# The all-zero row test of an attention kernel, moved from ScalarE to GpSimd and VectorE, with the orders of all engines laid out anew

## The chip, the cores and the metric

The kernel runs on one core of a Trainium2 chip. A core has TensorE (matrix products into PSUM), VectorE, ScalarE, GpSimd and SyncE, which issues DMAs. The engines run side by side, each through its own instructions in order, and meet at semaphores. The metric is device microseconds of one execution, from launch to end. Profiles come from one more execution; their times are counted from its first instruction.

## What is computed

32 independent graphs of 256 nodes with 384 features, each with a 256x256 adjacency. Stage one is attention with 12 heads of 32 columns; stage two is two layers of a graph network with masked exponentials. Both end with a residual and a layer norm.

```python
# attention: spatial_encoding and edge_encoding are both adj
scores = jnp.einsum('bqhd,bkhd->bhqk', q, k) * scale + bias        # bias = 2 * adj
row_nonzero = jnp.any(scores != 0, axis=-1, keepdims=True)
scores = jnp.where(row_nonzero, scores, -jnp.inf)
p = jnp.nan_to_num(jax.nn.softmax(scores, axis=-1))
out = jnp.einsum('bhqk,bkhd->bqhd', p, v).reshape(b, n, h) @ Wo.T + bo
# graph layer, twice
u = u_left * adj_tri + u_left * diag_mask + u_right * jnp.swapaxes(adj_tri, 1, 2)
e = jnp.exp(u) * adj
attention = e / (jnp.sum(e, axis=2, keepdims=True) + 1e-10)
h = relu(layer_norm(attention @ (h @ W_lin.T + b_lin)))
```

The test is the second line: a row of scores that is zero throughout must give zero, not the mean of V.

## The kernel before

A graph is processed in four stages, N, A, B and C, and a turn of the main loop works on up to four graphs at once, one in each stage, so that every engine always has independent work. All products are fp32 products made of fp32r parts: a value is split into a high part, which ScalarE writes as it empties PSUM (`..._hi`), and a low part, which VectorE gets by subtracting the high one (`..._lo`), and three products of parts are added in PSUM.

The work is cut into steps. XT turns x; QK makes queries and keys of four heads, whose parts SyncE restacks by DMA; V makes the values; S h makes the scores of head h; T h turns the exponentials; PV h multiplies them by V; N, R and OV make and apply the row factors of four heads; H splits the result; O is the output product, LN its norm. Of the graph layer l, ht turns h, m 0 to 2 and lin are products, u makes the logits, e the masked exponentials, ctx the weighted sum, z (zc for the second layer) its norm. AT and keep prepare the adjacency masks and the residual; affine, residual and store end a graph.

The order of the steps on each engine is a list for that engine, in `ORDERS` (L276 to L311); a step on an engine is the part of it that this engine does. PSUM has eight banks; `A_BANK` gives those of the attention steps, the others take banks 5 to 7 in turn, and a step that writes a bank waits until the last reader of its previous user is done (`bank_free`). So the order on TensorE, VectorE's pace and the bank table act together.

The test in the kernel before. In step S, VectorE writes the negated scores of both halves of the rows to `prob` and the row minimum of the negated scores to `nmax` (L1011). ScalarE then goes over `prob` twice. The first pass takes absolute values and sums them into `asum`; what it writes to `junk` is not used (L808). The second is the exponential with its sum in `esum`, in place (L813). In step N, VectorE inverts `esum` and multiplies it by `asum != 0` (L1019, L1022). An accumulated sum costs a second short instruction, an accumulator read.

Lines that the text returns to: L617 TensorE turns exponentials; L607 TensorE scores; L630 and L633 TensorE products of the high and low part of the turned exponentials with V; L825 ScalarE and L1037 VectorE split them (`pt_hi`, `pt_lo`); L998 VectorE low part of V; L1085 VectorE low part of m; L933 to L942 VectorE factors of z; L1106 and L1112 VectorE halves and low part of u and e; L1137 to L1147 VectorE residual; L1192 GpSimd low part of the heads (`ho_lo`); L1199 GpSimd standard deviation; L1204 GpSimd keep; L1209 GpSimd mask of e; L1215 and L1217 GpSimd affine.

Of the kernel before, what the change touches and what calls it, by code (L numbers as in the profile page):

```python
# [21 lines left out]
def adj_resnorm_kernel(nc, x, adj, Wq, Wk, Wv, bv, Wo, bo, Wl, Wr, Wlin, b_lin, ln_a, ln_b, out):  # L22
# [27 lines left out]
    with ExitStack() as ctx:  # L50
# [35 lines left out]
        junk = sb("junk", [P, NT, N], mybir.dt.bfloat16)  # L86
# [6 lines left out]
        rstd_a = sb("rstd_a", [P, NT])  # L93
# [28 lines left out]
        den = sb("den", [P, NT])  # L122
        std_b = sb("std_b", [P, NT])
        sden = sb("sden", [P, NT])
        zfac = sb("zfac", [P, NT])
        zoff = sb("zoff", [P, NT])
# [71 lines left out]
        s_abs = sem("scores_abs_summed")  # L198
# [1051 lines left out]
```

## Time and profile before

| | us |
|---|---|
| median of 3 runs | 2176.73 (2175.99 to 2177.95) |
| the profiled execution | 2177.7 |
| its span, first to last instruction | 2175.9 |
| TensorE busy | 2043.6 (94%) |
| VectorE busy | 1605.5 (74%) |
| ScalarE busy | 1578.1 (73%) |
| GpSimd busy | 457.0 (21%) |
| mean granted TensorE clock | 0.984 |

The three runs lie within 0.1% of each other. The span is what the windows and the timeline divide up; the 1.8 us between it and the time of the execution lie around it. A busy share says how much of the span an engine worked, not whether it was waited for, and TensorE's rows overlap, since a matmul starts before the one ahead of it has ended.

### The profile page before, as it was taken

How to read it: one execution, taken by the hardware profiler on the slowest of the kernel's cores; microseconds unless marked ns; L12 is line 12 of the kernel's file. 1: busy time of each engine (PE TensorE's matmuls, PEld its weight loads, DVE VectorE, ACT ScalarE, POOL GpSimd, SP SyncE). 2: the span in 40 equal slices, each digit the busy share in tenths (PEclk: the TensorE clock that was granted, in tenths of full speed). 3: DMA queues.
4: the chain of work that ended last, by engine and by line, in shares of the span. 5: the costliest groups of instructions: out<-in, count | busy, mean ns of one | idle time of the engine just before them, and what ended most of it. 6: DMA issues, size and time to landing. Idle time of an engine off the chain costs nothing.

```text
span 2175.9 us, 50271 instructions
## 1 busy us (share of the span) xinstructions
PE 2043.6 (94%) x14454; PEld 1977.4 (91%) x14454; DVE 1605.5 (74%) x4748; ACT 1578.1 (73%) x4959; POOL 457.0 (21%) x715
## 2 busy tenths in 40 slices
PE   6799999999999999999999999999999999999985
PEld 5699999999999999999999999999999999999974
DVE  4677777777787777787777787777777777777763
ACT  4677777777777777777777777777777777777752
POOL 0012222212222212222211222221122221122221
PEclk8899999999999999999999999999999999999996
DMA  5422222222222222222222222222222222222200
GB/s 143 105 61 64 61 63 60 60 70 60 61 66 56 68 68 55 65 65 56 72 60 59 65 66 55 68 60 63 65 62 59 64 60 67 63 60 56 54 20 8
DMA packets 141391, 136.90 MB, mean 63 GB/s; under 512 B 22564, under 2 KB 141352, under 8 KB 141352
## 3 DMA queue, kind: packets, MB, share of 16 engines
q1 hardware_dynamic: 139912, 135.24, 24.7%
q10 hardware_dynamic: 1440, 1.18, 0.2%
q8 instruction: 19, 0.31, 0.1%
q14 instruction: 20, 0.16, 0.0%
HBM read 48.24 MB, written 12.58 MB: 28 GB/s over the span
## 4 chain that ended last, share of the span: by engine, by line
PE 42%; issue 38%; POOL 11%; DVE 5%; ACT 2%; ACTq 1%; POOLq 0%; DMA 0%; DVEq 0%; SPq 0%
PE bank L531 6%; PE bank L532 6%; PE bank L536 6%; PE bank L521 4%; PE bank L522 4%; PE bank L523 4%; POOL cz L1215 3%; PE bank L633 2%; PE bank L617 2%; POOL um L1209 2%; POOL std_b L1199 2%; PE bank L630 2%; POOL cz L1217 2%; DVE stat_b L1123 1%; PE bank L607 1%
## 5 line engine op out<-in xcount | busy, mean ns | idle before, releaser
L813 ACT ACTIVATE prob<-prob,nmax 128x256 f32<-128x256 f32 x768 | 381.2, 501 | 0.0
L1011 DVE CUSTOM_DVE_ANT_0 prob<-bank,adj_in 128x256 f32<-128x256 f32 x768 | 291.4, 420 | 54.6 <-PE bank L607 39.4
L808 ACT ACTIVATE junk<-prob 128x256 bf16<-128x256 f32 x768 | 311.6, 412 | 12.0 <-DVE nmax L1011 12.0
L1209 POOL TENSOR_TENSOR um<-um,adjT 128x256 f32<-128x256 f32 x128 | 91.5, 737 | 1031.1 <-ACT um L905 1031.1
L825 ACT ACTIVATE pt_hi<-bank 128x512 fp32r<-128x512 f32 x384 | 229.4, 598 | 104.4 <-PE bank L633 93.2
L531 PE MATMUL bank<-h_hi,w_hi 128*128 128x256 f32 x1152 | 297.0, 286 | 2.9 <-ACT h_hi L877 2.8
L532 PE MATMUL bank<-h_hi,w_lo 128*128 128x256 f32 x1152 | 293.7, 283 | 0.0
L1037 DVE TENSOR_TENSOR pt_lo<-bank,pt_hi 128x512 fp32r<-128x512 f32 x384 | 259.9, 683 | 28.4 <-ACT pt_hi L825 25.3
L617 PE MATMUL bank<-ident,prob 128*128 128x128 f32 x1536 | 230.2, 276 | 41.3 <-DVE pt_lo L1037 20.7
L1085 DVE TENSOR_TENSOR m_lo<-bank,m_hi 128x512 fp32r<-128x512 f32 x192 | 132.5, 690 | 153.7 <-ACT m_hi L892 153.7
L617 PEld LDWEIGHTS bank<-ident,prob 128*128 128x128 f32 x1536 | 180.2, 141 | 59.1 <-DVE pt_lo L1037 24.3
L531 PEld LDWEIGHTS bank<-h_hi,w_hi 128*128 128x128 f32 x1152 | 218.3, 189 | 3.7 <-issue 3.4
L532 PEld LDWEIGHTS bank<-h_hi,w_lo 128*128 128x128 f32 x1152 | 218.4, 190 | 0.0
L536 PE MATMUL bank<-h_lo,w_hi 128*128 128x256 f32 x1152 | 200.7, 282 | 0.0
L633 PE MATMUL bank<-pt_lo,v_both 128*128 128x256 f32 x768 | 165.0, 296 | 27.4 <-DVE pt_lo L1037 27.4
L607 PE MATMUL bank<-stack 96*128 96x256 f32 x768 | 174.4, 309 | 5.2 <-DMA stack<-qk_part 2.6
L630 PE MATMUL bank<-pt_hi,v_both 128*128 128x256 f32 x768 | 169.9, 303 | 5.1 <-ACT pt_hi L825 2.8
L892 ACT ACTIVATE m_hi<-bank 128x512 fp32r<-128x512 f32 x192 | 114.8, 598 | 81.0 <-PE bank L536 69.5
L536 PEld LDWEIGHTS bank<-h_lo,w_hi 128*128 128x128 f32 x1152 | 165.2, 189 | 0.0
L633 PEld LDWEIGHTS bank<-pt_lo,v_both 128*128 128x128 f32 x768 | 119.0, 191 | 42.5 <-DVE pt_lo L1037 40.5
L531 PE MATMUL bank<-xt_hi,w_hi 128*128 128x256 f32 x576 | 151.6, 291 | 0.3 <-ACT xt_hi L772 0.3
L808 ACT ACTIVATION_READ_ACCUMULATOR junk<-prob 128x1 f32 x768 | 150.4, 196 | 0.0
(152 smaller groups left out, 5664.5 us busy)
## 6 DMA issues: line engine op xcount, KB each, us to landing
stack<-qk_part SPq DMA_DIRECT2D x1122, 64.0 KB, 2.0
xin<-in_x_dram SPq DMA_DIRECT2D x32, 384.0 KB, 3.1
x<-in_x_dram SPq DMA_DIRECT2D x32, 384.0 KB, 3.1
out_dram<-cz SPq DMA_DIRECT2D x32, 384.0 KB, 2.5
adj_in<-in_adj_dram SPq DMA_DIRECT2D x32, 256.0 KB, 2.7
um<-in_adj_dram SPq DMA_DIRECT2D x32, 256.0 KB, 2.7
prob<-in_L_gnn_Wq_dram SPq DMA_DIRECT2D x3, 192.0 KB, 2.5
prob<-in_L_gnn_Wk_dram SPq DMA_DIRECT2D x2, 192.0 KB, 4.6
```

The costliest lines, as they stand in the source:

```text
L531: pe.matmul(o, lh, rh, start=k == 0, stop=False)
L532: pe.matmul(o, ll, rh, start=False, stop=False)
L536: mm = pe.matmul(o, lh, rl, start=False, stop=k == len(terms) - 1)
L607: mm = pe.matmul(bank[bank_of(f"S{h}")][:, n * N:(n + 1) * N], stack[0:SR, 0, h, n * P:(n + 1) * P], stack[0:SR, 1, h, :], start=True, sto ...
L617: mm = pe.transpose(bank[bank_of(f"P{h}")][:, kt * N + n * P:kt * N + (n + 1) * P], prob[:, h // 2 % 2, h % 2, n, kt * P:(kt + 1) * P], id ...
L630: pe.matmul(o, v_pair(kt, g, i), pt_hi[:, 2 * i + kt, :], start=i == 0 and kt == 0, stop=False)
L633: mm = pe.matmul(o, v_pair(kt, g, i), pt_lo[:, 2 * i + kt, :], start=False, stop=i == 1 and kt == NT - 1)
L808: act.activation(junk[:, n, :], prob[:, h // 2 % 2, h % 2, n, :], ACT.Abs, accum_out=asum[:, h, n:n + 1]).then_inc(s_abs, 1)
L813: act.activation(p, p, ACT.Exp, bias=nmax[:, h, n:n + 1], scale=-1.0, accum_out=esum[:, h, n:n + 1]).then_inc(s_exp, 1)
L825: act.activation(pt_hi[:, 2 * (h % 2):2 * (h % 2) + 2, :], bank[bank_of(f"P{h}")][:, :].rearrange("p (k n) -> p k n", k=NT), ACT.Copy).the ...
L1011: dve.tensor_tensor_reduce(prob[:, h // 2 % 2, h % 2, n, :], bank[bank_of(f"S{h}")][:, n * N:(n + 1) * N], adj_in[:, n, :], -2.0, 3.0e38, ...
L1037: dve.tensor_tensor(pt_lo[:, ks, :], bank[bank_of(f"P{h}")][:, :].rearrange("p (k n) -> p k n", k=NT), r32(pt_hi[:, ks, :]), ALU.subtract) ...
```

## The change

The test is made in another way. GpSimd adds the two halves of each row of negated scores (256 columns to 128) and then the halves of the result (128 to 64), for both row tiles at once. A new step F on VectorE sums the 64 columns that are left. The row counts as nonzero if this sum is nonzero or if the row minimum is: N gets one operation more for it, `max(nmax != 0, asum)`. ScalarE's step S is left with the two exponentials; they wait for the half sum, because they overwrite what it reads. The next half sum waits for the quarter sum before, and the quarter sum waits for F of the head before, since each has one buffer. `junk` and its type go; some small factors share one tile.

The orders of all five engines, and seven entries of the bank table, are new. The diff, with one of the tables left out:

```diff
-                        for n in range(NT):
-                            i = 2 * h + n
-                            act.wait_ge(s_neg, at(t, 2 * HEADS, i + 1))
...
-                            act.activation(junk[:, n, :], prob[:, h // 2 % 2, h % 2, n, :], ACT.Abs,
-                                           accum_out=asum[:, h, n:n + 1]).then_inc(s_abs, 1)
+                        act.wait_ge(s_half, at(t, HEADS, h + 1))
                         for n in range(NT):
                             p = prob[:, h // 2 % 2, h % 2, n, :]
-                            act.wait_ge(s_abs, at(t, 2 * HEADS, 2 * h + n + 1))
                             act.activation(p, p, ACT.Exp, bias=nmax[:, h, n:n + 1], scale=-1.0,
                                            accum_out=esum[:, h, n:n + 1]).then_inc(s_exp, 1)
...
+                    if name == "F":
+                        h, = arg
+                        dve.wait_ge(s_fold, at(t, HEADS, h + 1))
+                        dve.tensor_reduce(asum[:, h, :], quarter_sum[:, :, :], axis=mybir.AxisListType.X,
+                                          op=ALU.add).then_inc(s_abs, 1)
...
                         dve.reciprocal(rsum[:, hs, :], esum[:, hs, :]).then_inc(s_rec, 1)
+                        dve.wait_ge(s_abs, at(t, HEADS, PER * (c + 1)))
+                        dve.scalar_tensor_tensor(out=asum[:, hs, :], in0=nmax[:, hs, :], scalar=0.0,
+                                                 in1=asum[:, hs, :], op0=ALU.not_equal,
+                                                 op1=ALU.max).then_inc(s_any, 1)
...
+                    if name == "S":
+                        h, = arg
+                        scores = prob[:, h // 2 % 2, h % 2, :, :]
+                        if h > 0 or not first:
+                            pool.wait_ge(s_fold, at(t, HEADS, h) if h > 0 else at(t - 1, HEADS, HEADS))
+                        pool.wait_ge(s_neg, at(t, 2 * HEADS, 2 * h + 2))
+                        pool.tensor_tensor(half_sum[:, :, :], scores[:, :, 0:N // 2], scores[:, :, N // 2:N],
+                                           ALU.add).then_inc(s_half, 1)
+                        if h > 0 or not first:
+                            pool.wait_ge(s_abs, at(t, HEADS, h) if h > 0 else at(t - 1, HEADS, HEADS))
+                        pool.wait_ge(s_half, at(t, HEADS, h + 1))
+                        pool.tensor_tensor(quarter_sum[:, :, :], half_sum[:, :, 0:N // 4], half_sum[:, :, N // 4:N // 2],
+                                           ALU.add).then_inc(s_fold, 1)
...
             "sp": [
-                ("AT",), ("XT",), ("store",), ("QK", 0), ("V",), ("adj",), ("QK", 1), ("QK", 2),
+                ("AT",), ("V",), ("XT",), ("store",), ("QK", 0), ("adj",), ("QK", 1), ("QK", 2),
             ],
...
-        A_BANK = {"XT0": 1, "XT1": 3, "QK0": 2, "QK1": 3, "QK2": 1, "V0": 3, "V1": 1, "O0": 3, "O1": 0, "AT": 2, "R0": 0, "R1": 1, "R2": 2,
+        A_BANK = {"XT0": 2, "XT1": 3, "QK0": 1, "QK1": 3, "QK2": 2, "V0": 0, "V1": 1, "O0": 2, "O1": 1, "AT": 2, "R0": 0, "R1": 1, "R2": 0,
```

Three places show how the tables move the work. The rows are the instructions of one engine in the order in which it meets them, with the line in that kernel.

VectorE, ahead of the residual (L1137 before, L1144 after): what stands between the last scores and the low part of m of layer 0. Before, from S3 on:

```order
L1011 ISA nmax 128x1
L1137 SCALAR_TENSOR_TENSOR cz<-cz,x1_res 128x384 x2
L1142 BN_STATS stat_f<-cz 128x6 x2
L1145 BN_AGGR stat_f<-stat_f 128x2 x2
L1147 TENSOR_SCALAR rstd_f<-stat_f 128x2
```

After, from S4 on; `quarter_sum` is what GpSimd leaves, so L1015 is F2:

```order
L1008 ISA nmax 128x1
L980 TENSOR_TENSOR xt_lo<-bank2,xt_hi 128x512
L980 TENSOR_TENSOR xt_lo<-bank3,xt_hi 128x256
L1015 TENSOR_REDUCE asum<-quarter_sum 128x2
L1144 SCALAR_TENSOR_TENSOR cz<-cz,x1_res 128x384 x2
L1149 BN_STATS stat_f<-cz 128x6 x2
L1152 BN_AGGR stat_f<-stat_f 128x2 x2
L1154 TENSOR_SCALAR factors_of<-stat_f 128x2
L1092 TENSOR_TENSOR m_lo<-bank7,m_hi 128x512
```

S4 and XT now stand ahead of the residual, F2 between them and it, and the low part of m00 directly behind it, where S4 stood between before.

GpSimd, from the affine passes to the masks. Before:

```order
L1215 TENSOR_TENSOR cz<-cz,a_row 128x384
L1217 TENSOR_TENSOR cz<-cz,b_row 128x384
L1220 TENSOR_TENSOR rstd_f<-rstd_f,power 128x2
L1179 COPY mask<-um 128x128
L1180 COPY mask<-adjT 128x128
```

After:

```order
L1235 TENSOR_TENSOR cz<-cz,a_row 128x384
L1237 TENSOR_TENSOR cz<-cz,b_row 128x384
L1202 TENSOR_TENSOR half_sum<-prob 128x256
L1207 TENSOR_TENSOR quarter_sum<-half_sum 128x128
L1202 TENSOR_TENSOR half_sum<-prob 128x256
L1207 TENSOR_TENSOR quarter_sum<-half_sum 128x128
L1186 COPY mask<-um 128x128
L1187 COPY mask<-adjT 128x128
```

The sums of S2 and S3 stand between the affine passes and the masks, and the power of the residual (L1220 before) comes after S4.

TensorE, from T7 to the scores of head 11 (`cz` turned is ht of layer 1). Before:

```order
L617 MATMUL bank3<-ident,prob 128x128 x4
L630 MATMUL bank4<-pt_hi,v_both 128x256 x2
L633 MATMUL bank4<-pt_lo,v_both 128x256 x2
L607 MATMUL bank1<-stack 128x256 x2
L617 MATMUL bank2<-ident,prob 128x128 x4
L630 MATMUL bank4<-pt_hi,v_both 128x256 x2
L633 MATMUL bank4<-pt_lo,v_both 128x256 x2
L630 MATMUL bank4<-pt_hi,v_both 128x256 x2
L633 MATMUL bank4<-pt_lo,v_both 128x256 x2
L607 MATMUL bank0<-stack 128x256 x2
L684 MATMUL bank7<-ident,cz 128x128 x4
```

After, from T6, which stood ahead of ctx before:

```order
L624 MATMUL bank2<-ident,prob 128x128 x4
L624 MATMUL bank3<-ident,prob 128x128 x4
L637 MATMUL bank4<-pt_hi,v_both 128x256 x2
L640 MATMUL bank4<-pt_lo,v_both 128x256 x2
L614 MATMUL bank1<-stack 128x256 x2
L637 MATMUL bank4<-pt_hi,v_both 128x256 x2
L640 MATMUL bank4<-pt_lo,v_both 128x256 x2
L624 MATMUL bank2<-ident,prob 128x128 x4
L637 MATMUL bank4<-pt_hi,v_both 128x256 x2
L640 MATMUL bank4<-pt_lo,v_both 128x256 x2
L614 MATMUL bank0<-stack 128x256 x2
L691 MATMUL bank7<-ident,cz 128x128 x4
```

T6 and T7 now both follow ctx, and T8 stands between PV6 and PV7 instead of ahead of both.

## Rows read from the trace of the kernel before

**Rows 1.** The page, part 1: busy time and share of each engine.
```profile
PE 2043.6 (94%) x14454; PEld 1977.4 (91%) x14454; DVE 1605.5 (74%) x4748; ACT 1578.1 (73%) x4959; POOL 457.0 (21%) x715
```

**Rows 2.** Windows by turn: length, busy us (instructions) per engine, granted clock, DMA share.
```profile
1018.71:1083.57 64.86, 62.77 (x451) 60.95 (x451) 49.52 (x149) 48.79 (x155) 14.13 (x23) 1.00 0.25 63
...
sum 1945.96, PE 1882.64 PEld 1828.59 DVE 1484.24 ACT 1464.83 POOL 424.75; mean PE 62.75 PEld 60.95 DVE 49.47 ACT 48.83 POOL 14.16
```

**Rows 3.** Windows inside one turn; the third lies in the first.
```profile
1004.54:1042.17 37.63, 35.54 (x256) 33.80 (x256) 30.45 (x95) 28.77 (x92) 10.32 (x17) 1.00 0.25 67
1042.17:1069.41 27.24, 27.24 (x198) 27.17 (x197) 19.08 (x53) 20.04 (x65) 3.82 (x6) 1.00 0.24 56
1030.21:1042.17 11.96, 10.35 (x71) 8.99 (x70) 9.90 (x31) 9.06 (x28) 3.36 (x5) 1.00 0.40 96
```

**Rows 4.** Timeline, TensorE: start, us, line, tiles, [idle before, releaser].
```profile
1008.44 0.48 PE L607 MATMUL bank<-stack 96*128 96x256 f32 x2
1009.40 0.66 PE L617 MATMUL bank<-ident,prob 128*128 128x128 f32 x4 [0.48 <-DVE v_both L998]
...
1033.34 0.51 PE L633 MATMUL bank<-pt_lo,v_both 128*128 128x256 f32 x2 [0.22 <-DVE pt_lo L1037]
...
1037.57 0.41 PE L607 MATMUL bank<-stack 96*128 96x256 f32 x2
1038.64 0.66 PE L617 MATMUL bank<-ident,prob 128*128 128x128 f32 x4 [0.66 <-DVE pt_lo L1037]
...
1039.62 0.39 PE L630 MATMUL bank<-pt_hi,v_both 128*128 128x256 f32 x2
1040.68 0.50 PE L633 MATMUL bank<-pt_lo,v_both 128*128 128x256 f32 x2 [0.68 <-DVE pt_lo L1037]
...
1042.17 0.29 PE L531 MATMUL bank<-xt_hi,w_hi 128*128 128x256 f32 x1
1042.29 0.28 PE L532 MATMUL bank<-xt_hi,w_lo 128*128 128x256 f32 x1
```

**Rows 5.** Instructions by line and form: xcount, busy us, mean ns, idle before.
```profile
L808 ACT ACTIVATE junk<-prob 128x256 bf16<-128x256 f32 x768 | 311.6, 412 | 12.0 <-DVE nmax L1011 12.0
...
L808 ACT ACTIVATION_READ_ACCUMULATOR junk<-prob 128x1 f32 x768 | 150.4, 196 | 0.0
...
L1209 POOL TENSOR_TENSOR um<-um,adjT 128x256 f32<-128x256 f32 x128 | 91.5, 737 | 1031.1 <-ACT um L905 1031.1
...
L1142 DVE BATCH_NORM_STATS2 stat_f<-cz 128x6 f32<-128x384 f32 x64 | 32.2, 542 | 0.0
...
L1106 DVE TENSOR_TENSOR um<-um 128x128 f32<-128x128 f32 x128 | 31.0, 283 | 0.0
```

**Rows 6.** Single lines on VectorE: ns min/median/max, first and last start.
```profile
L1112 DVE TENSOR_TENSOR m_lo<-um,m_hi x128: 412/426/1020, 126.1 to 2157.8; 128x256 fp32r<-128x256 f32 x128
...
L1137 DVE SCALAR_TENSOR_TENSOR cz<-cz,x_res x64: 546/566/1273, 170.2 to 2169.3; 128x384 f32<-128x384 f32 x64
...
L1037 DVE TENSOR_TENSOR pt_lo<-bank,pt_hi x384: 656/683/693, 42.9 to 2096.3; 128x512 fp32r<-128x512 f32 x192
```

**Rows 7.** Timeline, VectorE, around z and around V.
```profile
1038.80 0.75 DVE L933 SCALAR_TENSOR_TENSOR sden<-std_b,den 128x2 f32<-128x2 f32 x1 [0.22 <-POOL std_b L1199]
1039.67 0.17 DVE L940 RECIPROCAL zfac<-sden 128x2 f32<-128x2 f32 x1
...
1073.65 1.02 DVE L998 TENSOR_TENSOR v_both<-bank,v_both 128x384 fp32r<-128x384 f32 x2
```

**Rows 8.** Timeline, GpSimd: the copy of x1, and the affine passes.
```profile
1038.72 0.82 POOL L1204 COPY x_res<-x 128x768 f32<-128x768 f32 x1
...
1074.82 1.01 POOL L1215 TENSOR_TENSOR cz<-cz,a_row 128x384 f32<-128x384 f32 x1 [2.58 <-ACT cz L920]
1075.91 1.00 POOL L1217 TENSOR_TENSOR cz<-cz,b_row 128x384 f32<-128x384 f32 x1
...
1077.97 1.01 POOL L1217 TENSOR_TENSOR cz<-cz,b_row 128x384 f32<-128x384 f32 x1
```

More of the change, by code:

```diff
@@ L85, in adj_resnorm_kernel @@
         prob = sb("prob", [P, 2, 2, NT, N])
-        junk = sb("junk", [P, NT, N], mybir.dt.bfloat16)
+        half_sum = sb("half_sum", [P, NT, N // 2])
+        quarter_sum = sb("quarter_sum", [P, NT, N // 4])
         nmax = sb("nmax", [P, HEADS, NT])
@@ L92, in adj_resnorm_kernel @@
         stat_a = sb("stat_a", [P, NT, 8])
-        rstd_a = sb("rstd_a", [P, NT])
+        factors_of = sb("factors_of", [P, 7, NT])
+        rstd_a = factors_of[:, 0, :]
         x1_res = sb("x1_res", [P, NT, H])
@@ L121, in adj_resnorm_kernel @@
         stat_b = sb("stat_b", [P, NT, 8])
[L122 to L126, printed above, removed]
+        den = factors_of[:, 1, :]
+        std_b = factors_of[:, 2, :]
+        sden = factors_of[:, 3, :]
+        zfac = factors_of[:, 4, :]
+        zoff = factors_of[:, 5, :]
         stat_f = sb("stat_f", [P, NT, 8])
-        rstd_f = sb("rstd_f", [P, NT])
+        rstd_f = factors_of[:, 6, :]
         def r32(ap):
@@ L197, in adj_resnorm_kernel @@
         s_neg = sem("scores_negated")
-        s_abs = sem("scores_abs_summed")
+        s_half = sem("scores_folded_to_half")
+        s_fold = sem("scores_folded_to_quarter")
+        s_abs = sem("scores_summed")
+        s_any = sem("row_extreme_found")
         s_exp = sem("exp_done")
@@ L298, in adj_resnorm_kernel @@
             "dve": [
[7 rows of a table removed]
[8 rows of a table added]
             ],
             "pool": [
-                ("affine",), ("residual",), ("AT",), ("e", 0), ("ctx", 0), ("keep",), ("H", 0), ("e", 1), ("H", 1),
-                ("H", 2), ("ctx", 1), ("O",),
[3 rows of a table added]
             ],
@@ L799, in body @@
                         h, = arg
-                        for n in range(NT):
-                            i = 2 * h + n
-                            act.wait_ge(s_neg, at(t, 2 * HEADS, i + 1))
-                            if i >= 2:
-                                act.wait_ge(s_abs, at(t, 2 * HEADS, i - 1))
-                            elif not first:
-                                act.wait_ge(s_abs, at(t - 1, 2 * HEADS, 2 * HEADS + i - 1))
-                            act.activation(junk[:, n, :], prob[:, h // 2 % 2, h % 2, n, :], ACT.Abs,
-                                           accum_out=asum[:, h, n:n + 1]).then_inc(s_abs, 1)
+                        act.wait_ge(s_half, at(t, HEADS, h + 1))
                         for n in range(NT):
                             p = prob[:, h // 2 % 2, h % 2, n, :]
-                            act.wait_ge(s_abs, at(t, 2 * HEADS, 2 * h + n + 1))
                             act.activation(p, p, ACT.Exp, bias=nmax[:, h, n:n + 1], scale=-1.0,
@@ L1019, in body @@
                         dve.reciprocal(rsum[:, hs, :], esum[:, hs, :]).then_inc(s_rec, 1)
+                        dve.wait_ge(s_abs, at(t, HEADS, PER * (c + 1)))
+                        dve.scalar_tensor_tensor(out=asum[:, hs, :], in0=nmax[:, hs, :], scalar=0.0,
+                                                 in1=asum[:, hs, :], op0=ALU.not_equal,
+                                                 op1=ALU.max).then_inc(s_any, 1)
+                        dve.wait_ge(s_any, at(t, HC, c + 1))
                         dve.wait_ge(s_rec, at(t, HC, c + 1))
```

4 lines of the change are left out of this document (2 added, 2 removed), and 44 rows, old and new, of the table ORDERS.

## The prediction

> **What bounds the kernel now.** I read the busy shares first, then the windows, then the timeline of TensorE, then what stands behind each of its waits. TensorE is busy 94% of the span, VectorE 74%, ScalarE 73%, GpSimd 21% [rows 1]. The windows of one turn of the loop say how steady this is: 30 turns take 1945.96 us, 64.87 each, with TensorE at 62.75, VectorE 49.47, ScalarE 48.83 and GpSimd 14.16 us busy [rows 2]. The granted clock is 1.00 there, so the clock is no term. Everything outside these 30 turns (110.6 us ahead, some 119 us behind) has latency chains of its own, and I leave it as it is.
>
> Busy time flatters TensorE, since a matmul's row of 0.28 us is followed by the next after 0.12 us (starts 1042.17 and 1042.29) [rows 4]. So I look for starts that come later than this cadence. Call the first matmul of V the start of a turn (1004.54, next 1069.41). From there to the end of S11 (scores of head 11) the turn takes 37.63 us, and from there to the next V 27.24 us, in which TensorE shows no idle time [rows 3]. The work of the first part, block by block at its undisturbed cadence, comes to about 33.7 us, so some 3.9 us are waits. Four are large. T1 starts at 1009.40 where S2 before it would have been through at 1008.76: 0.64 us for VectorE's low part of V. T8 starts at 1038.64 instead of 1037.81: 0.83 us. The last products of PV7 start at 1040.68 instead of 1039.86: 0.82 us. Another PV waits at 1033.34, with 0.22 us of idle time and some 0.4 us late [rows 4]. The last three all wait for VectorE's pt_lo (L1037). The other 1.2 us are pieces of 0.1 to 0.3 us around ctx and after each restart. The prize is thus at most 3.9 us of a turn of 64.87, and it hangs on VectorE's queue in the stretch from ctx to ht, where VectorE is busy 9.90 of 11.96 us [rows 3].
>
> **What goes.** ScalarE loses 768 absolute-value passes and as many accumulator reads, 311.6 and 150.4 us of busy time [rows 5], 14.4 us per turn, so it falls from 48.8 to about 34.4 us of a turn. None of that is on the path by itself: TensorE does not wait for the passes. It helps in two ways. High parts come sooner, so that VectorE can follow sooner, and the orders have more room. A head's chain keeps its length: negation, then two passes of 0.6 us pitch, then two exponentials before; negation, then one GpSimd pass, then two exponentials now.
>
> **What GpSimd gets.** Per head a half sum (two SBUF inputs, 256 elements out) and a quarter sum (128 out). The nearest row for the first is 0.74 us (L1209, same shape). For the second, the step from 0.74 us at 256 to 1.01 us at 384 elements [rows 5, 8] leads to 0.46 us at 128; bounds are 0.34 (1.01 us shared out by elements, with nothing fixed) and 0.74. With gaps of 0.08 us between dependent GpSimd operations [rows 8], 1.36 us a head, 16.3 us a turn (14 to 20). GpSimd comes to 30.5 us of a turn: not a bound, but a queue in which the masks, the mean and variance powers and ho_lo now stand behind sums.
>
> **What VectorE gets.** Twelve reductions of 128 elements. No row shows one. A two-input operation of 128 elements takes 0.28 us (L1106), statistics of 384 take 0.55 us [rows 5], and a reciprocal of two elements 0.17 [rows 7]. I take 0.28, since the element count is the same, with 0.17 and 0.55 as ends: 3.4 us a turn (2.0 to 6.6). Three short operations on 8 elements for the row minimum add 0.5 us.
>
> **What they do to each other.** L1112 takes 0.412 us in some executions and 1.020 in others; L1137 0.546 to 1.273. Both read two SBUF tiles, and the long ones lie beside GpSimd work. L1037, which reads one tile from SBUF and one from PSUM, stays within 0.656 to 0.693 [rows 6]. L933, also with two SBUF inputs, takes 0.75 us on two elements at 1038.80, while GpSimd copies x1 from 1038.72 [rows 7, 8]. A turn has 20 such two-input operations on VectorE (4 L1112, 4 L1106, 2 L1137, 4 of the z factors, 6 of N). With GpSimd busy half the time, a blocked one waits about 0.3 us on average: 0.15 each, 3 us a turn, of which about 1.5 us is there today. Net 1.4 us; ends 0 and 10.5 (each by 0.6). VectorE then has 49.5 + 3.4 + 0.5 + 1.4 = 54.8 us in a turn of 63: 87%.
>
> The Trainium skill says why ("SBUF — State Buffer", section Who interferes with whom): VectorE and GpSimd share a port pair as an exclusive lock, taken by a VectorE operation with two SBUF inputs against a GpSimd operation that reads SBUF, while PSUM-fed operations and tensor_reduce stay out of it. The rows agree for the first two kinds, 1.020 against 0.412 and at most 0.693; no row here shows a reduction. By this rule the twelve reductions are never lengthened by the new sums. Without it they could be, which the end of 0.55 us above covers.
>
> **What is moved, walked through one turn.** Times are from V's first matmul, durations as above, every other one as in the trace.
> At the start, T0 and T1 now use banks that V does not, so T1 no longer waits. But S2 and S3 now sit in V's two banks, and VectorE ends its low part of V at 5.26 as before [rows 7]. S2 waits until about 4.8 and S3 until 5.3: the same wait under another name, 0.6 us. XT now stands ahead of the first m and fills 0.65 us in which h_lo is made; 0.2 us are won.
> In the middle something is lost. GpSimd's affine passes end at about 10 (9.57 in the trace [rows 8]), and only then comes S2's half, its quarter at 11.5. VectorE is through XT at 10.7 and stands at F2 until 11.5. Queued behind F2 are residual, whose two L1137 meet the sums of S3 (plus 0.6 to 1.2 us), and the low part of m00. That comes at 15.8, and m01 is due at 15.5 in the same bank: 0.3 to 0.4 us of a new TensorE wait. Up to QK0 I count 1.0 us of waits.
> From ctx to ht, QK0's low part is now after T5 and F7 and F8 are added, but TensorE has T6 and T7 behind ctx instead of T6 ahead of it, and T8 after PV6. I find e_lo 0.5 us late, PV6 0.4, PV7 0.3, ht 0.1 late: 1.3 us where 2.9 stood. The exponentials no longer trail, because ScalarE's step S is half as long.
> Summed as waits, 2.3 us plus 0.3 of restarts against 3.9: 1.3 us won. Summed as a clock from V, S11 ends at 35.5 to 35.8 against 37.63: 1.8 to 2.1. I take 1.6.
> In the second part VectorE idled a lot before, so F9 to F11, F0 and N fit. The tight place is the last ho_lo: GpSimd has it 3.65 us after PV11, and O now needs it 3.69 after, since S1 no longer lies between. I charge 0 to 0.1.
> On SyncE, the load for V now stands ahead of XT's and the store's and waits for GpSimd's keep, at about 25 of the turn. XT's load lands by 29, needed a turn later; the store lands by 28, and z overwrites its tile at 33. Hidden, 5 us of cover.
>
> **The sum.** 30 turns x 1.6 = 48 us off the profiled execution's 2177.7 (span 2175.9): 2129.7. The median of the runs is 1 us below that execution, so 2129.
>
> **Rivals.**
> Nearly all waits go. For it: ScalarE has 30 us free in a turn, so high parts come early. Against it: the waits named are for VectorE, which gets more work. A turn of 61.2 gives 2177.7 - 30 x 3.7 = 2067, one of 62.3 gives 2100. Chance 0.17.
> The waits only move: F2, m00 and the z factors lose what T7 to PV7 win, or the S steps of GpSimd hold back z. A turn of 64.2 to 65.0, 2158 to 2182. Chance 0.09, half of it within 0.2%.
> Slower, VectorE's queue becomes the bound from h_lo to T7's low part. I count no idle time in it there, so each further 0.1 us appears on TensorE. It holds 7 reductions and 11 two-input operations. With reductions of 0.55 us (7 x 0.27 = 1.9) and each lock dearer by 0.2 (2.2), 4.1 us against my 1.6: the point from which it decides is 1.6 us, or an average of 0.15 us on the 11 with reductions at their middle. Taking 2.6 us, a turn of 65.9 and 2177.7 + 30 = 2208. For it: 87% on an in-order queue, and L1137 at 1.273. Against: the second part has slack, and each turn's lag is made up there. Chance 0.19.
> That the test is not moved at all is excluded by the order of instructions: no pass of L808's kind is left on ScalarE.
>
> **The numbers.** Forecast case (2105 to 2158) 0.55, all waits gone 0.17, moved only 0.09, slower 0.19. A measurement here tells about 0.2%, 4 us. Faster is 0.55 + 0.17 + 0.05 = 0.77; same 0.04; slower 0.19. The range of 2085 to 2190 leaves out the lower half of the second case and the slower one past its threshold.
>
> **What would show it.** Right: ScalarE near 34.4 us a turn, GpSimd near 30, VectorE near 55, a turn of 63.3; S2 waiting for v_both at the start; m01 or T7 and PV7 with short waits for VectorE; L1137 and L1112 more often near 1 us. Wrong: a reduction far from 0.28 us, VectorE above 58 us a turn, TensorE waiting for prob because an exponential waited for a half sum, or idle time in the second part.

## The result, and the profile after

The kernel after takes 2128.12 us (median of four runs, 2125.71 to 2129.55), the kernel before 2177.03 (2175.99 to 2177.95): ratio 0.9774, interval 0.9757 to 0.9791. That is 49 us less, and 1 us under the forecast of 2129. The profiled execution took 2129.02 us, with a span of 2127.3. The share of busy time comes first, as in [rows 1]:

```profile
PE 2037.9 (96%) x14454; PEld 1976.3 (93%) x14454; DVE 1720.6 (81%) x5228; ACT 1292.2 (61%) x3423; POOL 929.4 (44%) x1483
```

TensorE has the same work as before (x14454). The windows from V to V, columns as in [rows 2], 30 turns again: the first full one, one from the middle, the sum.

```profile
96.19:158.47 62.28, 62.01 (x451) 60.77 (x451) 48.21 (x150) 38.80 (x104) 23.10 (x40) 1.00 0.21 52
...
sum 1895.75, PE 1874.03 PEld 1824.60 DVE 1589.69 ACT 1195.43 POOL 862.95; mean PE 62.47 PEld 60.82 DVE 52.99 ACT 39.85 POOL 28.77
```

The 30 turns between the second and the last start of V took 1945.81 us before and take 1895.75 now. So 50.1 us went there, and what lies around them grew by 1.5: together the 48.6 us of the spans (2175.9 - 2127.3). Behind the last V stood 133.5 us and now stand 135.4. A steady turn is 63.23 us where [rows 2] have 64.87; I had forecast 63.3.

Inside one turn, cut as in [rows 3]: V to the end of S11, from there to the next V, and the stretch from ctx.

```profile
980.38:1016.35 35.97, 35.23 (x255) 33.76 (x255) 32.59 (x104) 23.17 (x61) 20.11 (x32) 1.00 0.22 61
1016.35:1043.62 27.27, 27.27 (x198) 27.07 (x197) 20.59 (x59) 16.73 (x46) 8.85 (x14) 1.00 0.30 69
```

The second part took 27.24 us and takes 27.27. All that a turn gained, 37.63 - 35.97 = 1.66 us, was gained in the first part, where the waits of [rows 4] stood. TensorE's timeline there, with the waits that are left:

```profile
983.91 1.04 PE L624 MATMUL bank<-ident,prob 128*128 128x128 f32 x8
985.13 0.96 PE L614 MATMUL bank<-stack 96*128 96x256 f32 x4 [0.18 <-DVE v_both L995]
...
995.14 1.04 PE L624 MATMUL bank<-ident,prob 128*128 128x128 f32 x8
996.46 0.39 PE L538 MATMUL bank<-h_hi,w_hi 128*128 128x256 f32 x1 [0.28 <-DVE m_lo L1092]
...
1013.03 0.40 PE L637 MATMUL bank<-pt_hi,v_both 128*128 128x256 f32 x2
1013.51 0.51 PE L640 MATMUL bank<-pt_lo,v_both 128*128 128x256 f32 x2
1013.85 0.60 PE L624 MATMUL bank<-ident,prob 128*128 128x128 f32 x4
1014.21 0.48 PE L637 MATMUL bank<-pt_hi,v_both 128*128 128x256 f32 x2
1014.88 0.50 PE L640 MATMUL bank<-pt_lo,v_both 128*128 128x256 f32 x2 [0.19 <-DVE pt_lo L1044]
```

Counted from start to start, as in the prediction, S2 is 0.43 us late for V's low part, m01 0.53 us for m00's low part, PV6 0.24 and PV7 0.35 us for their pt_lo (L1044). T8's wait of 0.83 us is gone (it starts at 1013.85, directly behind PV6), PV7's of 0.82 has become 0.35, and m01's is new. This is where m01's comes from, first on VectorE, then on GpSimd:

```profile
990.34 1.01 DVE L980 TENSOR_TENSOR xt_lo<-bank,xt_hi 128x512 fp32r<-128x512 f32 x2
991.69 0.29 DVE L1015 TENSOR_REDUCE asum<-quarter_sum 128x2 f32<-128x128 f32 x1 [0.34 <-POOL quarter_sum L1207]
991.90 1.82 DVE L1144 SCALAR_TENSOR_TENSOR cz<-cz,x_res 128x384 f32<-128x384 f32 x2
993.64 1.01 DVE L1149 BATCH_NORM_STATS2 stat_f<-cz 128x6 f32<-128x384 f32 x2
994.79 0.25 DVE L1152 BATCH_NORM_AGGREGATE stat_f<-stat_f 128x2 f32<-128x6 f32 x2
995.07 0.73 DVE L1154 TENSOR_SCALAR factors_of<-stat_f 128x2 f32<-128x2 f32 x1
995.72 0.68 DVE L1092 TENSOR_TENSOR m_lo<-bank,m_hi 128x512 fp32r<-128x512 f32 x1
```

```profile
989.41 1.01 POOL L1237 TENSOR_TENSOR cz<-cz,b_row 128x384 f32<-128x384 f32 x1
990.38 0.74 POOL L1202 TENSOR_TENSOR half_sum<-prob 128x256 f32<-128x256 f32 x1
991.20 0.46 POOL L1207 TENSOR_TENSOR quarter_sum<-half_sum 128x128 f32<-128x128 f32 x1
991.82 0.74 POOL L1202 TENSOR_TENSOR half_sum<-prob 128x256 f32<-128x256 f32 x1 [0.16 <-POOL quarter_sum L1207]
992.64 0.66 POOL L1207 TENSOR_TENSOR quarter_sum<-half_sum 128x128 f32<-128x128 f32 x1
993.24 0.62 POOL L1186 COPY mask<-um 128x128 f32<-128x128 f32 x1
```

The affine passes end 10.0 us behind V, the quarter sum of S2 11.3, and VectorE stands idle for 0.34 us at F2. Then both residual operations run beside sums (1.82 us for two), an operation on two elements takes 0.73, and m00's low part is done at 996.40, 16.0 us behind V.

### The profile page after: what moved, and what is told of

It is laid out like the page before. It is cut to its first block, busy times and chain, and to the rows that moved or that the text cites. A ratio compares the mean times of both kernels' runs of the same rounds, so it can differ in the third digit from the quotient of the medians.

```text
span 2127.3 us, 49799 instructions
## 1 busy us (share of the span) xinstructions
PE 2037.9 (96%) x14454; PEld 1976.3 (93%) x14454; DVE 1720.6 (81%) x5228; ACT 1292.2 (61%) x3423; POOL 929.4 (44%) x1483
## 4 chain that ended last, share of the span: by engine, by line
PE 43%; issue 23%; DVE 17%; POOL 11%; ACT 2%; SPq 1%; DVEq 1%; POOLq 0%; DMA 0%; ACTq 0%
PE bank L538 6%; PE bank L539 6%; PE bank L543 6%; PE bank L528 4%; PE bank L529 4%; PE bank L530 4%; PE bank L614 4%; POOL um L1229 3%; DVE prob L1008 3%; POOL half_sum L1202 2%; DVE m_lo L1092 2%; PE bank L691 2%; DVE pt_lo L1044 2%; POOL quarter_sum L1207 2%; PE bank L640 2%
## 5 line engine op out<-in xcount | busy, mean ns | idle before, releaser
L1202 POOL TENSOR_TENSOR half_sum<-prob 128x256 f32<-128x256 f32 x384 | 290.5, 756 | 295.6 <-DVE nmax L1008 281.2
L1207 POOL TENSOR_TENSOR quarter_sum<-half_sum 128x128 f32<-128x128 f32 x384 | 184.8, 481 | 348.7 <-DVE asum L1015 330.6
L1044 DVE TENSOR_TENSOR pt_lo<-bank,pt_hi 128x512 fp32r<-128x512 f32 x384 | 259.3, 682 | 5.0 <-ACT pt_hi L822 4.0
L822 ACT ACTIVATE pt_hi<-bank 128x512 fp32r<-128x512 f32 x384 | 220.8, 592 | 53.6 <-PE bank L624 43.0
L538 PEld LDWEIGHTS bank<-h_hi,w_hi 128*128 128x128 f32 x1152 | 218.7, 190 | 20.7 <-DVE m_lo L1092 15.8
L624 PE MATMUL bank<-ident,prob 128*128 128x128 f32 x1536 | 218.5, 275 | 4.4 <-ACT prob L810 4.4
L614 PE MATMUL bank<-stack 96*128 96x256 f32 x768 | 168.6, 303 | 9.4 <-DVE v_both L995 5.8
L1055 DVE TENSOR_TENSOR heads<-bank,heads_lo 64x256 f32<-64x256 f32 x192 | 80.1, 417 | 92.7 <-ACT heads_lo L834 91.2
```

The costliest lines, as they stand in the source:

```text
L538: pe.matmul(o, lh, rh, start=k == 0, stop=False)
L614: mm = pe.matmul(bank[bank_of(f"S{h}")][:, n * N:(n + 1) * N], stack[0:SR, 0, h, n * P:(n + 1) * P], stack[0:SR, 1, h, :], start=True, sto ...
L624: mm = pe.transpose(bank[bank_of(f"P{h}")][:, kt * N + n * P:kt * N + (n + 1) * P], prob[:, h // 2 % 2, h % 2, n, kt * P:(kt + 1) * P], id ...
L822: act.activation(pt_hi[:, 2 * (h % 2):2 * (h % 2) + 2, :], bank[bank_of(f"P{h}")][:, :].rearrange("p (k n) -> p k n", k=NT), ACT.Copy).the ...
L1044: dve.tensor_tensor(pt_lo[:, ks, :], bank[bank_of(f"P{h}")][:, :].rearrange("p (k n) -> p k n", k=NT), r32(pt_hi[:, ks, :]), ALU.subtract) ...
L1202: pool.tensor_tensor(half_sum[:, :, :], scores[:, :, 0:N // 2], scores[:, :, N // 2:N], ALU.add).then_inc(s_half, 1)
```

## The experiments

Twelve kernels were run, each against the kernel before on the same chip. Ratios are against it.

**Is it the orders or the test?** The first two kernels each have one half of the change.

orders_only has the new step orders and banks with ScalarE's old test:

```
             "act": [
-                ("V",), ("T", 0), ("zc",), ("T", 1), ("ht", 0), ("AT",), ("S", 2), ("S", 3), ("m", 0, 0), ("XT",),
...
+                ("V",), ("T", 0), ("T", 1), ("zc",), ("AT",), ("ht", 0), ("XT",), ("m", 0, 0), ("S", 2), ("S", 3),
...
```

> The new orders and the new bank table with the old test: ScalarE takes the absolute sums, GpSimd and VectorE have no sums. Theory: the orders need ScalarE's shorter step S. In them S6 stands ahead of u, and S7 and S8 ahead of T6, so with 0.8 us more in each S the high part of T6 comes about 1.6 us later and PV6, T8 and PV7 wait again: a turn of 64.3 to 65.3 us, 2160 to 2190 us, against 63.23 in the changed kernel. Rival: the orders and banks alone are the gain, and the test is beside the path: 63.0 to 63.5, about 2125 to 2135 us.

Measured: 2162.61 us, 0.9931 (0.9915 to 0.9948), a turn of 64.20. So 14 of the 49 us come with the orders alone, within the theory's time. T1's wait has moved to S2 (0.53), T8's is gone, and PV6 has one of 0.98 us, for ScalarE:

```profile
1031.78 0.41 PE L609 MATMUL bank<-stack 96*128 96x256 f32 x2
1033.00 0.51 PE L632 MATMUL bank<-pt_hi,v_both 128*128 128x256 f32 x2 [0.82 <-ACT pt_hi L827]
1033.72 0.50 PE L635 MATMUL bank<-pt_lo,v_both 128*128 128x256 f32 x2 [0.22 <-DVE pt_lo L1039]
```

ScalarE's own timeline has two heads with their absolute sums in a row just ahead of that pt_hi. new_no_test, below, has the same orders without these passes, and there this wait is gone: PV6 starts 0.24 us behind S9 (1002.64 after 1002.40).

test_only has the new test in the old orders, with F2 and F3 ahead of the residual and of m00's low part; test_only_late has them behind:

```
-                ("zc",), ("V",), ("T", 0), ("S", 2), ("T", 1), ("ht", 0), ("S", 3), ("F", 2), ("residual",), ("S", 4),
-                ("F", 3), ("m", 0, 0), ("N", 0), ("XT",), ("store",), ("m", 0, 1), ("T", 2), ("S", 5), ("F", 4), ("S", 6),
+                ("zc",), ("V",), ("T", 0), ("S", 2), ("T", 1), ("ht", 0), ("S", 3), ("residual",), ("S", 4), ("m", 0, 0),
+                ("F", 2), ("XT",), ("store",), ("m", 0, 1), ("T", 2), ("F", 3), ("S", 5), ("N", 0), ("S", 6), ("F", 4),
```

> The new test with the old orders of TensorE, ScalarE and SyncE and the old banks; F and GpSimd's S are put into the old orders of VectorE and GpSimd, F one step or two behind the S of its head. Theory: TensorE still waits for the low part of V at T1 and for pt_lo at T8 and PV7, and F7 and F8 and the lock make VectorE later there: a turn of 64.4 to 65.5 us, 2165 to 2200 us. Rival: ScalarE's relief is the gain wherever the steps stand: 63.2 to 63.8, about 2130 to 2145 us.

> As test_only, but F2 and F3 stand behind the low part of m00 and XT, N0 three steps later, and every further F one step later, so that no F stands ahead of the residual or of m00. Theory: most of the loss of test_only was the place of F2 and F3 (its new waits at lin, m01 and u, 2.0 us a turn, are for low parts of m and lin), so those go and the waits of before stay: a turn of 64.6 to 65.6 us, 2168 to 2200 us. Rival: the old orders cannot carry the test at all, since VectorE has 4 us more work and the lock in any place: above 66.3 us a turn, over 2220 us.

Measured: 2248.75 us, 1.0323 (1.0305 to 1.034), and 2209.55, 1.014 (1.0125 to 1.0156); turns of 67.20 and 65.79. The first came out slower than both its theory and its rival, the second slower than its theory (up to 2200) but not as slow as its rival (above 2220). VectorE's queue tells the first one's story:

```profile
1046.94 0.29 DVE L1014 TENSOR_REDUCE asum<-quarter_sum 128x2 f32<-128x128 f32 x1 [1.71 <-POOL quarter_sum L1206]
1047.14 1.81 DVE L1143 SCALAR_TENSOR_TENSOR cz<-cz,x_res 128x384 f32<-128x384 f32 x2
```

A reduction placed ahead of its data holds the whole queue for 1.71 us; lin then waits 1.0 us for m00's low part. With F2 and F3 later that wait is gone, but u waits 1.0 us for l_lo, and T8 (0.82) and PV7 (0.85) wait as before:

```profile
1036.96 0.41 PE L527 MATMUL bank<-m_hi,h_hi 128*128 128x384 f32 x1 [0.85 <-DVE l_lo L1097]
```

**What does the test cost at all?** Two kernels have no test, in the old and in the new orders; each takes out ScalarE's passes and feeds the row factor from the exponentials' sums:

```
-                            act.activation(junk[:, n, :], prob[:, h // 2 % 2, h % 2, n, :], ACT.Abs,
-                                           accum_out=asum[:, h, n:n + 1]).then_inc(s_abs, 1)
...
-                        dve.scalar_tensor_tensor(out=rsum[:, hs, :], in0=asum[:, hs, :], scalar=0.0,
+                        dve.scalar_tensor_tensor(out=rsum[:, hs, :], in0=esum[:, hs, :], scalar=0.0,
```

> The kernel before with ScalarE's absolute sums left out and nothing in their place: the row test is not computed (N compares the sum of the exponentials with zero instead). Orders and banks are the old ones. It shows what ScalarE's relief is worth in them. Theory: TensorE's large waits there are for VectorE (v_both at T1, pt_lo at T8 and PV7), and only the waits behind ScalarE shrink: a turn of 64.2 to 64.8 us, 2155 to 2175 us. Rival: relief lets VectorE follow sooner everywhere: 63.0 to 63.6, about 2120 to 2140 us.

> The same omission in the new orders and banks (no absolute sums, no sums on GpSimd, no F; the test is not computed). Theory: against orders_only (64.20 us a turn) ScalarE's relief takes away the waits behind pt_hi and ends near short_sums (62.51) less the twelve reductions, of which few are on the path: 62.2 to 62.5 us a turn, 2094 to 2104 us. Rival: relief and orders do not add up: above 63.0.

Measured: old_no_test 2174.67 us, 0.9983 (0.9973 to 0.9992), a turn of 64.89; new_no_test 2110.38, 0.9691 (0.9676 to 0.9706), a turn of 62.71. The theory for old_no_test had the time right (2155 to 2175) and the turn too short (64.2 to 64.8); the one for new_no_test had 2094 to 2104 and missed. Together with the kernels above:

| | ScalarE's test | no test | GpSimd's and VectorE's test |
|---|---|---|---|
| old orders | 2177.0 | 2174.7 | 2209.6 |
| new orders | 2162.6 | 2110.4 | 2128.1 |

(Median us. The kernel before lay between 2177.0 and 2179.8 beside them, so differences of up to some 3 us between the cells say little. The new test in the old orders is the better of the two placements that were tried; they differ by 39 us, and a third might do better.)

In the old orders, taking 14.4 us of summed durations a turn off ScalarE is worth 2.4 us in all by the table, and 3.7 by its ratio (0.0017 x 2178), and nothing in a steady turn (64.89 us against 64.87): T8 and PV7 wait for VectorE as long as before (0.82 and 0.85 us, start to start):

```profile
1034.97 0.66 PE L617 MATMUL bank<-ident,prob 128*128 128x128 f32 x4 [0.67 <-DVE pt_lo L1027]
...
1037.02 0.51 PE L633 MATMUL bank<-pt_lo,v_both 128*128 128x256 f32 x2 [0.69 <-DVE pt_lo L1027]
```

In the new orders it is worth 52.2 us, 1.49 in a steady turn (64.20 - 62.71). The 0.98 us for which PV6 waited for ScalarE are the largest piece of that; the rest was not taken apart. The new test costs 34.9 us in the old orders as placed, 17.7 in the new. Neither part of the change explains the 49 us; the two need each other.

**What is the 17.7 made of?** lock_only is new_no_test with GpSimd's two sums per head in the same places, on constant weights, so that nobody waits for them and VectorE reduces nothing:

```
+                        w = w_lo[:, Q_, 0:NT, :]
...
+                        pool.tensor_tensor(load[:, :, :], r32(w[:, :, 0:N // 2]), r32(w[:, :, N // 2:N]),
+                                           ALU.add).then_inc(s_abs, 1)
```

> new_no_test plus GpSimd sums of the same shapes, at the places of the changed kernel, on constant weights, for which nobody waits: GpSimd's share of the port alone, without F and without new waits (the test is not computed). Theory: VectorE's busy time rises by 1.5 to 2.5 us a turn through the lock, L1144's counterpart and the copy of the row factors first, and 0.3 to 0.6 us of it reach TensorE through the low part of m00. Rival: the loss of 0.72 us from short_sums to the changed kernel is all waiting (F2 for the quarter sum): within 0.1 us a turn of new_no_test.

Measured: 2118.29 us, 0.9726 (0.9711 to 0.974), 7.9 us above new_no_test, and 0.21 in a steady turn (62.92 against 62.71). Theory (0.3 to 0.6 us a turn) and rival (within 0.1) both missed, one above and one below. GpSimd's work costs that though nobody waits for its results, and one turn of each shows it on VectorE, 48.62 against 49.49 us with the same 147 instructions, where the theory had 1.5 to 2.5 more. GpSimd's own later steps stand behind these sums too, and their share of the 7.9 us was not separated. Columns as in [rows 2]:

```profile
970.57:1033.27 62.70, 62.15 (x451) 60.94 (x451) 48.62 (x147) 39.72 (x106) 14.58 (x22) 1.00 0.26 65
```

```profile
975.63:1038.54 62.91, 62.33 (x452) 60.88 (x451) 49.49 (x147) 39.76 (x106) 29.73 (x46) 1.00 0.26 65
```

The residual operation in both, first without the sums, then with them (ns min/median/max):

```profile
L1129 DVE SCALAR_TENSOR_TENSOR cz<-cz,x_res x64: 546/642/1271, 166.1 to 2102.1; 128x384 f32<-128x384 f32 x64
```

```profile
L1129 DVE SCALAR_TENSOR_TENSOR cz<-cz,x_res x64: 548/940/1273, 168.6 to 2110.5; 128x384 f32<-128x384 f32 x64
```

short_sums is the kernel after with GpSimd's sums cut to one column, so that all waits, reductions and orders stay; the test is then not computed:

```
-                        pool.tensor_tensor(half_sum[:, :, :], scores[:, :, 0:N // 2], scores[:, :, N // 2:N],
+                        pool.tensor_tensor(half_sum[:, :, 0:1], scores[:, :, 0:1], scores[:, :, N // 2:N // 2 + 1],
```

> The changed kernel with GpSimd's two sums cut to one column per row tile, same places and semaphores; the row test is then not computed (the sums see one column). Takes away the length of the sums and nearly all of their lock on VectorE. Theory: F2 no longer waits, the two L1144 return to 0.55 to 0.85 us, the low part of m00 is in time and the 0.5 us wait of m01 goes, with some of the later ones: 0.5 to 1.0 us a turn, 62.2 to 62.7, 2097 to 2112 us. Rival: sums and lock lie beside the path: at most 0.1 us a turn, above 2124 us.

Measured: 2104.08 us, 0.966 (0.9643 to 0.9676), a turn of 62.51, as the theory had it. GpSimd's sums, by their length, cost 24 us of the kernel after: the residual's operation goes back to a median of 551 ns from 902, and m01 does not wait.

This kernel is 6 us faster than the one with no test at all. Half of that can be placed. S2 waits 0.12 us longer in new_no_test (0.54 against 0.42), and 0.11 of it stands in VectorE's queue ahead of V's low part, where the norm of the attention sums up its statistics. First new_no_test, then short_sums:

```profile
972.18 0.25 DVE L1056 BATCH_NORM_AGGREGATE stat_a<-stat_a 128x2 f32<-128x6 f32 x2 [0.26 <-DVE stat_a L1053]
```

```profile
969.53 0.25 DVE L1071 BATCH_NORM_AGGREGATE stat_a<-stat_a 128x2 f32<-128x6 f32 x2 [0.15 <-DVE stat_a L1068]
```

The gap adds up to 8.1 or 8.2 us in each kernel of this document that keeps the small factors in tiles of their own (the one before, orders_only, both without a test, lock_only), and to 5.2 in each that has them in one tile, as the kernel after. The second group also has the new test's semaphores, and which of the two shortens the gap was not tried. Where S2 waits for V's low part, this is worth some 3 us (30 x 0.11) that are neither the orders nor the length of the sums; without it the 17.7 may well be 3 larger. The other half of the 6 us I can't place. The comparisons of lock_only with new_no_test and of short_sums with the kernel after stay within a group: the sums alone cost 7.9 us on top of no test, and 24 on top of the rest of the test, where VectorE also waits for them at F2.

f_thrice has every reduction read its columns three times:

```
-                        dve.tensor_reduce(asum[:, h, :], quarter_sum[:, :, :], axis=mybir.AxisListType.X,
+                        dve.tensor_reduce(asum[:, h, :], quarter_sum[:, :, :].unsqueeze(2).to_broadcast([P, NT, 3, N // 4]),
+                                          axis=mybir.AxisListType.XY,
```

> The changed kernel with one edit: F reads each of its 64 columns three times (the sum is three times as large, the test the same), so a reduction takes about 0.54 us instead of 0.276. Theory: VectorE's queue sets the pace from h_lo of layer 0 to the low part of T7, with 7 reductions in it, so 7 x 0.27 = 1.9 us a turn appear on TensorE, of which up to 0.5 is taken up by idle time ahead of F2: 64.4 to 65.1 us, 2165 to 2187 us. Rival: the queue has slack, under 0.4 us a turn, below 2142 us.

Measured: 2160.75 us, 0.9918 (0.9902 to 0.9935), a turn of 64.25. The theory had 2165 to 2187: somewhat less came. One reduction goes from 276 to 543 ns:

```profile
L1015 DVE TENSOR_REDUCE asum<-quarter_sum x384: 531/543/554, 26.4 to 2078.4; 128x2 f32<-128x384 f32 x192
```

Twelve times 0.267 is 3.2 us of VectorE's time in a turn, and TensorE ends it 1.02 us later. The seven reductions of the critical stretch add 1.9 of it. If the other five fit into idle time, about half of what is added in the stretch reaches the end, neither all nor none; that split was not measured.

**Which places are left?** m00_first is the kernel after with m00's low part ahead of the residual on VectorE:

```
-                ("residual",), ("m", 0, 0), ("S", 5), ("F", 3), ("lin", 0), ("S", 6), ("N", 0), ("F", 4),
+                ("m", 0, 0), ("residual",), ("S", 5), ("F", 3), ("lin", 0), ("S", 6), ("N", 0), ("F", 4),
```

> The changed kernel with VectorE taking the low part of m00 ahead of the residual (F2 keeps its place). Theory: m00's low part comes at 12.2 instead of 16.0 us of the turn, the wait of 0.53 us at m01 goes, and the residual, 0.6 us later, delays nothing that TensorE waits for: 0.2 to 0.5 us a turn, 62.7 to 63.0, 2112 to 2122 us. Rival: VectorE's queue has the same work up to T7's low part, so the wait comes back there in full: 2125 to 2131 us.

Measured: 2111.96 us, 0.9687 (0.9673 to 0.97), a turn of 62.73, at the fast end of the theory's range. m00's low part now starts at 985.24, 11.6 us behind V instead of 15.3, and the residual behind it takes 1.29 us instead of 1.82, since the sums beside it have moved on:

```profile
985.24 0.69 DVE L1092 TENSOR_TENSOR m_lo<-bank,m_hi 128x512 fp32r<-128x512 f32 x1
985.85 1.29 DVE L1144 SCALAR_TENSOR_TENSOR cz<-cz,x_res 128x384 f32<-128x384 f32 x2
```

The 16.2 us won are 0.50 a turn, the size of m01's wait, and m01 no longer waits, as it does not in new_no_test and short_sums. Against no test (2110.38) nothing measurable is left of the test's price; but new_no_test has the longer gap of above, and against short_sums (62.51) 0.22 us a turn remain. The wait at m01 is thus the largest that is left and most of the price of the new test.

v_first takes in addition V's low part ahead of zc (the layer norm and z's factors), for S2's wait; s10_first takes in addition S10 ahead of PV7:

```
-                ("zc",), ("V",), ("T", 0), ("T", 1), ("S", 2), ("S", 3), ("ht", 0), ("S", 4), ("XT",), ("F", 2),
+                ("V",), ("zc",), ("T", 0), ("T", 1), ("S", 2), ("S", 3), ("ht", 0), ("S", 4), ("XT",), ("F", 2),
```

```
-                ("PV", 6), ("T", 8), ("PV", 7), ("S", 10), ("ht", 1), ("S", 11), ("QK", 1), ("m", 1, 0), ("lin", 1),
+                ("PV", 6), ("T", 8), ("S", 10), ("PV", 7), ("ht", 1), ("S", 11), ("QK", 1), ("m", 1, 0), ("lin", 1),
```

> m00_first, and V ahead of zc on VectorE. ScalarE takes the factors of zc only after T0 and T1, at 5.1 us of the turn, so zc's 0.45 us behind V should cost it nothing, while V's first low part is ready 0.5 us sooner and S2's wait of 0.43 us shrinks to what S3 waits for V's second low part: 0.1 to 0.3 us a turn under m00_first, 3 to 9 us. Rival: V's second low part, which hangs on ScalarE's high part at 4.2 us, is what counts: within 2 us of m00_first.

> v_first, and S10 ahead of PV7 on TensorE. Theory: PV7 waits 0.35 us for the low part of T7, which hangs on z and not on TensorE, so 0.24 us of S10 go into that wait: 0.1 to 0.24 us a turn under v_first, 3 to 7 us. Rival: ht of layer 1 right behind waits for z, which comes no sooner: within 2 us of v_first.

Measured: v_first 2119.51 us, 0.9721 (0.9708 to 0.9735), 7.6 us slower than m00_first, where the theory had it 3 to 9 us faster and the rival within 2 us. Both missed. S2's wait is gone, and a wait at PV0 has come in its place, 0.59 us from start to start:

```profile
983.15 0.40 PE L637 MATMUL bank<-pt_hi,v_both 128*128 128x256 f32 x2
983.99 0.51 PE L640 MATMUL bank<-pt_lo,v_both 128*128 128x256 f32 x2 [0.43 <-DVE pt_lo L1044]
```

V's two low parts took 1.26 us instead of 1.02, because the second had to wait for ScalarE, and z's three small operations now stand between them and T0's low part. s10_first came to 2117.19 us, 0.9717 (0.9704 to 0.973), 2.3 us under v_first; the intervals overlap, and a steady turn is 62.87 us against 62.95. The theory had 3 to 7 us there, the rival at most 2. m00_s10 is m00_first with S10 ahead of PV7 and V where it was:

> m00_first, and S10 ahead of PV7 on TensorE, with V and zc as in the changed kernel. In s10_first this edit took 0.07 us a turn from v_first. Theory: the gain is of that size here too, since ht waits for z right behind: 0 to 0.1 us a turn, 2109 to 2112 us. Rival: it was masked there by the wait at the start: 0.15 to 0.24 us a turn, below 2108 us.

Measured: 2109.9 us, 0.9686 (0.9673 to 0.9699), within the theory's range. PV7's wait falls to 0.11 us, ht of layer 1 behind it takes 0.98 us instead of 0.82, and a steady turn is 62.64 us against 62.73. The times of this kernel and of m00_first can't be told apart, as they were not run side by side. Either beats both kernels: 65 to 67 us under the kernel before, 16 to 18 under the one after.

## Why the prediction was right, and where its steps were off

**The mechanism held in its main places, and the closeness of the number is partly luck.** The prize lay in the first part of the turn, and all of it came from there; S11 ends at 35.97 where I had 35.5 to 35.8, and the second part did not change. The start kept its wait under another name: S2, 0.43 us for 0.6. m01's new wait, charged 0.3 to 0.4, is 0.53. PV6 and PV7 wait 0.24 and 0.35 us where I had 0.4 and 0.3. Two small terms did not show: e_lo, charged 0.5 us, and ht. So the last stretch was 0.7 us better than walked through, m01 0.13 to 0.23 worse.

The number itself stood between two counts of mine that did not agree: 1.3 us a turn by waits, 1.8 to 2.1 by the clock from V. I took 1.6 without a reason for the middle, and 1.66 came, outside both. Four sums below (VectorE, ScalarE, GpSimd and the ends of the program) were off as well, without much effect on the total.

**What I gave no number to is the relief itself.** "None of that is on the path by itself" holds in the old orders (a turn of 64.89 us without the passes, 64.87 with them). In the new ones the passes would be on the path: orders_only stands at 64.20 where new_no_test has 62.71. That the change needs both halves was in the words "the orders have more room" and in no term.

**m01 was mis-sized on VectorE.** I had m00's low part ready at 15.8 and it came at 16.0, as two rows show. F2 was free at 11.3 where I had 11.5; the residual's pair then took its 1.82 us, within my "0.6 to 1.2 more", but L1154, on two elements, took 0.73 us instead of 0.17, and that was in no term. My list of 20 operations that GpSimd can hold up had only those with two inputs. The medians of two operations with one input from SBUF say that it was short. Before (L1030, L1147 there) they never rose above 0.296 and 0.170 us:

```profile
L1037 DVE COPY heads_lo<-rsum x96: 294/721/731, 49.3 to 2048.7; 128x256 f32<-128x256 f32 x96
...
L1154 DVE TENSOR_SCALAR factors_of<-stat_f x32: 169/736/740, 173.2 to 2122.6; 128x2 f32<-128x2 f32 x32
```

And one on my list, L1113 (L1106 before), never was longer (279 to 284 ns): there GpSimd stands idle until ScalarE hands on what comes of it, so nothing runs beside it. No GpSimd row of the whole trace overlaps one of its rows. What decides is what stands beside an operation in the two queues, not how many there are of its kind. My sign "L1112 more often near 1 us" hardly came for the same line after (L1119: mean 592 ns for 556, longest 871 for 1020).

**VectorE's sum was 1.6 us too high** (53.2 us a turn where I had 54.8). A reduction takes the 0.28 us that I took from L1106 (median 276 ns), but the next operation starts before it has ended: 1002.73 is followed at 1002.92, 0.19 us later. So the twelve take 2.3 us of the queue, not 3.4. The orders also take 0.8 us off by themselves (48.69 us in a turn of orders_only, 49.52 before), which I had not counted.

```profile
1002.73 0.27 DVE L1015 TENSOR_REDUCE asum<-quarter_sum 128x2 f32<-128x128 f32 x1
1002.92 0.41 DVE L1008 CUSTOM_DVE_ANT_0 prob<-bank,adj_in 128x256 f32<-128x256 f32 x1
```

**ScalarE's sum was wrong in the same way, by more.** It fell by 8.9 us a turn to 39.9, not by 14.4 to 34.4. I added the passes' 311.6 us and the accumulator reads' 150.4 [rows 5], but a read overlaps the pass behind it. Before, the passes of one head read:

```profile
1035.65 0.42 ACT L808 ACTIVATE junk<-prob 128x256 bf16<-128x256 f32 x1 [0.35 <-DVE nmax L1011]
1035.97 0.19 ACT L808 ACTIVATION_READ_ACCUMULATOR junk<-prob 128x1 f32 x1
1036.07 0.40 ACT L808 ACTIVATE junk<-prob 128x256 bf16<-128x256 f32 x1
1036.37 0.19 ACT L808 ACTIVATION_READ_ACCUMULATOR junk<-prob 128x1 f32 x1
1036.47 0.49 ACT L813 ACTIVATE prob<-prob,nmax 128x256 f32<-128x256 f32 x1
```

From one pass to the next it is 0.40 us, and 24 x 0.40 is 9.6. My "two passes of 0.6 us pitch" was off by this too. It cost the forecast nothing, since the steady turn's large waits are for VectorE in both kernels.

**GpSimd** came to 28.97 us a turn for 30.5. A half sum takes 0.756 us and a quarter 0.481 on average, as sized, 14.8 us for twelve heads; the rest of my 16.3 were gaps, which are not busy time.

**The ends of the program** I had left as they were; they grew by 1.5 us. Where in them was not looked into.

**On the rivals.** "Nearly all waits go" stayed away: 1.55 us of named waits are left. Of "VectorE's queue the bound" f_thrice showed the slope: 1.02 us of 1.9 added in the stretch reach TensorE, where I had written that each further 0.1 us would. If that slope holds, the point from which that rival decides lay further out than 1.6 us. And "the waits only move" is what the same test does in the old orders, worse than I had priced it: 2209.6 us.

**The shared port.** lock_only measures, in the orders without F, what I had put at 1.4 us a turn of VectorE's time: 0.87 us, and 0.2 of TensorE's. The reductions stay between 265 and 290 ns with GpSimd busy 44% of the time:

```profile
L1015 DVE TENSOR_REDUCE asum<-quarter_sum x384: 265/276/290, 25.7 to 2045.6; 128x2 f32<-128x128 f32 x192
```

The Trainium skill ("SBUF — State Buffer", section Who interferes with whom) has tensor_reduce never contending on this chip, and the row agrees. The same section counts copy and tensor_scalar, in the modes that use both ports, among those that take the shared pair. The medians of L1037 and L1154 above agree with that as well, and I had read past it.

## What to carry to other kernels

Moving work off an engine is worth what the orders around it let through: 2 to 4 us in the old orders, 52 in the new, with the same work removed. So price a relief together with the wait that it removes, and look for that wait by name. When a step must wait for a slow engine, look at what is queued behind it: a reduction ahead of its data cost 1.71 us of an in-order queue, and one low part moved ahead of the residual gave 16 us back. For queue time, take the distance from start to start, not durations: pass and accumulator read, and small reductions, overlap their followers.

## What I had not expected of the hardware

Copies and tensor_scalar on VectorE, with one SBUF input, are held up beside GpSimd as two-input operations are; reductions, with one input too, are not (at most 290 ns, above). The copy of 256 columns took 0.29 us at 999.60, with GpSimd idle, and 0.73 us at 1023.10 in the same turn, beside ho_lo:

```profile
999.60 0.29 DVE L1037 COPY heads_lo<-rsum 128x256 f32<-128x256 f32 x1
...
1023.10 0.73 DVE L1037 COPY heads_lo<-rsum 128x256 f32<-128x256 f32 x1
```

```profile
1022.93 0.74 POOL L1212 TENSOR_TENSOR ho_lo<-heads,ho_hi 128x256 fp32r<-128x256 f32 x1
```

It works the other way too. GpSimd's copy of 128 columns (L1186) takes 289 ns at its shortest and 620 at its median, where before it stayed at 290 to 293; at 993.24 it stands beside the residual pair of VectorE:

```profile
L1186 POOL COPY mask<-um x32: 289/620/626, 107.6 to 2065.5; 128x128 f32<-128x128 f32 x32
```
